# A four-layer GNN kernel: attention terms from weight-times-vector products, byte edge types, filter tiles moved between stages

## The edit

- Layer 0: the adjacency product takes replicated-float32 (fp32r) operands, the right-hand side as a high and a low part; the projection's eight float32 matmuls are spread between the counting matmuls, and two of them come after the degree.
- Layer 1: a block matrix of a_src and a_dst is multiplied with the weight matrix first, and the attention terms of the nodes come from eight matmuls with 16 columns. The projection of the nodes comes after chunk 0 of stage A, and its low part is made in round 0 of stage R.
- The edge types travel as bytes with the edge indices and are loaded once.
- The one-hot target rows (DT16) are made chunk by chunk within stage A.
- The low parts of the filter's hidden rows (and of its weights) are made on VectorE instead of GpSimd up to group 8.
- Stage A holds 12 filter tiles, stage R 20, and 8 come between layers 1 and 2. In layer 2 the first four filter loads are issued ahead, and late filter rows have four buffers.

```diff
-KP = 10
-FILTER_A = (0, 2, 5, 8, 11, 14, 17, 20, 22)
-FILTER_R = (22, 24, 26, 28, 30, 32, 34, 37, 40)
+KP = 8
+KT = 10
+FILTER_A = (0, 2, 3, 4, 6, 7, 8, 10, 12)
+FILTER_R = (12, 15, 17, 20, 22, 25, 27, 30, 32)
...
+        hWs = [EN[:, k].rearrange("p g n -> p (g n)").rearrange("p (h c) -> p h c", h=NH) for k in range(2)]
+        adjT = DT[:, 0].rearrange("p h e -> p (h e)")[:, 0:NH * N].rearrange("p (h n) -> p h n", h=NH)
+        A_sd = u(3420, KC * 2 * HD)
+        Wa = u(3484, KC, 2 * HD)
...
+        late = [W2S_16[:].bitcast(F32)[:, k * C:(k + 1) * C] for k in range(4)]
...
-            sp.wait_ge(sem("l0_hW_ps"), 1)
             if layers > 1:
+                load(sp, LW[:, 0:KC], d["L1_W"], "L1_Wn")
+                load(sp, V[:, 1], row(d["L1_gamma"]), "l1_affine")
+                load(sp, V[:, 2], row(d["L1_beta"]), "l1_affine")
+                sp.wait_ge(sem("l0_hW_ps"), 2)
                 load(sp, WN[:], d["L1_WT"], "L1_W")
-            if layers > 1:
-
-                sp.wait_ge(sem("x_done"), 1)
-                def types(i, b, wait):
-                    c = i * 2 + b
-                    if wait:
-                        sp.wait_ge(sem("l1a_onehots"), c - 1)
-                    sp.dma_start(typ[:, b], d["type_rows"][:, bass.ds(c * CE, CE)]).then_inc(sem(f"in_type{b}"), 16)
-                types(0, 0, False)
-                types(0, 1, False)
+                sp.wait_ge(sem("f_split"), 2)
                 rbf(0)
                 rbf(1)
-                sp.wait_ge(sem("l1_esd"), 1)
-                load(sp, V[:, 1], row(d["L1_gamma"]), "l1_affine")
-                load(sp, V[:, 2], row(d["L1_beta"]), "l1_affine")
+                sp.wait_ge(sem("x_done"), 1)
+                load(sp, typ, rows8[2].partition_broadcast(HD), "types")
                 rbf(2)
                 rbf(3)
...
-                    if c + 2 < NCH:
-                        types(c // 2 + 1, c % 2, True)
...
+                for t in range(4):
+                    filter_load(t)
+                rbf(KT)
+                rbf(KT + 1)
+                for t in range(KP * G, KT * G):
+                    filter_store(t)
                 for t in range(T):
-                    filter_load(t)
-                    if t % 8 == 0 and KP + 2 + t // 8 < NG:
-                        rbf(KP + 2 + t // 8)
+                    if t >= 4:
+                        filter_load(t)
+                    if t % 8 == 0 and KT + 2 + t // 8 < NG:
+                        rbf(KT + 2 + t // 8)
...
-                pool.wait_ge(sem("f_split_hi"), 1)
-                pool.tensor_tensor(WF2[:, 1], raw_f[:, 0], f(WF2[:, 0]), ALU.subtract).then_inc(sem("f_split"), 1)
-                pool.wait_ge(sem("f_split"), 1)
-                pool.tensor_tensor(BF2[32:33], raw_f[32:33, 1], f(BF2[32:33]), ALU.subtract).then_inc(sem("f_split"), 1)
-                for g in range(KP):
-                    filter_low(g)
...
+                    targets(g, g % 2, g >= 2)
+                    if g == 0:
+                        for late_g in range(KP, KT):
+                            filter_low(late_g)
+                    columns(g, g % 2, g >= 2)
...
+                act.wait_ge(sem("l1_wa_ps"), 1)
+                act.activation(Wa.rearrange("p a b -> p (a b)"), bank(2)[:, 64:128], ACT.Copy).then_inc(sem("l1_wa"), 1)
                 norm("n1")
+                act.preload_act_table_set("softplus")
                 transposed("n1", 3, hT)
+                act.wait_ge(sem("in_l2_weights"), 80)
+                filter_soft(0)
                 act.wait_ge(sem("l1_h_ps"), 1)
                 for h in range(NH):
                     act.activation(TAB[:, 0, 0, h], bank(5 + h), ACT.Copy).then_inc(sem("l1_tab_hi"), 1)
 
                 if layers > 2:
-                    act.preload_act_table_set("softplus")
-                    act.wait_ge(sem("in_l2_weights"), 80)
                     act.wait_ge(sem("in_ew"), 16)
-                    filter_soft(0)
...
+                for g in range(KP, KT):
+                    filter_soft(g)
+                act.preload_act_table_set("natural_log_exp_and_others")
                 norm("n1o")
+                for t in range(KP * G, KP * G + G):
+                    filter_evict(t)
             if layers > 2:
                 norm("n2")
                 act.preload_act_table_set("softplus")
+                for t in range(KP * G + G, KT * G):
+                    filter_evict(t)
...
+            def hW_part(n):
+
+                h, k = divmod(n, KC)
+                m = pe.matmul(bank(5 + h), hT[:, k, h * P:(h + 1) * P], WN[:, k], start=k == 0, stop=k == KC - 1)
+                if k == KC - 1:
+                    m.then_inc(sem("l0_hW_ps"), 1)
+
+            parts = 0
+            for i in range(T // 2 // G):
+                pe.wait_ge(sem("l0_onehots"), i + 1)
+                if i < T // 2 // G - 1:
+                    pe.wait_ge(sem("l0_sources"), i + 1)
+                for t in range(i * G, i * G + G):
+                    for k in range(2):
+                        for h in range(NH):
+                            m = pe.matmul(bank(h)[:, 0:N], EN16[:, t + k * (T // 2), h * P:(h + 1) * P],
+                                          SN16[k][:, t], start=t + k == 0, stop=t + k == T // 2)
+                if i == T // 2 // G - 1:
+                    m.then_inc(sem("l0_count"), 1)
+                if i == 0:
+                    pe.wait_ge(sem("turned"), 2 * TURNS.index("n0") + 2)
+                    pe.wait_ge(sem("in_L0_W"), 16)
+                if i in (0, 1, 2, 3, 5, 7):
+                    hW_part(parts)
+                    parts += 1
             pe.wait_ge(sem("l0_adj"), 1)
+            pe.wait_ge(sem("fills"), 1)
             for h in range(NH):
                 for k in range(NH):
-                    m = pe.matmul(bank(2)[:, h:h + 1], adjT[:, k, h * P:(h + 1) * P], one_col[:, 0:1],
+                    m = pe.matmul(bank(2)[:, 2 * h:2 * h + 2], adjT[:, k, h * P:(h + 1) * P], ones[:, 0:2],
                                   start=k == 0, stop=k == NH - 1)
             m.then_inc(sem("l0_deg"), 1)
-            pe.wait_ge(sem("l0_hW"), 1)
-            for h in range(NH):
-                for k in range(NH):
-                    m = pe.matmul(bank(h), adjT[:, k, h * P:(h + 1) * P], hW[:, k, :], start=k == 0, stop=k == NH - 1)
+            hW_part(6)
+            hW_part(7)
+            for part in range(2):
+                pe.wait_ge(sem("l0_hW"), part + 1)
+                for h in range(NH):
+                    for k in range(NH):
+                        m = pe.matmul(bank(h), adjT[:, k, h * P:(h + 1) * P], hWs[part][:, k, :],
+                                      start=part + k == 0, stop=part + k == NH)
             m.then_inc(sem("l0_ps"), 1)
+            if layers > 1:
+                pe.wait_ge(sem("in_L1_Wn"), 16)
+                pe.wait_ge(sem("l1_a"), 1)
+                for k in range(KC):
+                    for j in range(KC):
+                        m = pe.matmul(bank(2)[:, 64 + k * 2 * HD:64 + (k + 1) * 2 * HD], LW[:, j, k * P:(k + 1) * P],
+                                      A_sd[:, j * 2 * HD:(j + 1) * 2 * HD], start=j == 0, stop=j == KC - 1)
+                m.then_inc(sem("l1_wa_ps"), 1)
...
-                pe.wait_ge(sem("in_L1_W"), 16)
-                node_mm(5, hT, WN).then_inc(sem("l1_h_ps"), 1)
+                pe.wait_ge(sem("l1_wa"), 1)
+                for h in range(NH):
+                    for k in range(KC):
+                        m = pe.matmul(bank(2)[:, 128 + h * 2 * HD:128 + (h + 1) * 2 * HD], hT[:, k, h * P:(h + 1) * P],
+                                      Wa[:, k], start=k == 0, stop=k == KC - 1)
+                m.then_inc(sem("l1_es_ps"), 1)
                 pe.wait_ge(sem("in_l2_weights"), 80)
                 filter_hidden(0)
                 pe.wait_ge(sem("l1_esd"), 1)
-                pe.wait_ge(sem("l1_tab"), 1)
...
                     if c == 0:
+                        pe.wait_ge(sem("in_L1_W"), 16)
+                        node_mm(5, hT, WN).then_inc(sem("l1_h_ps"), 1)
                         filter_hidden(1)
...
+                for g in range(KP, KT):
+                    filter_hidden(g)
+                for t in range(KP * G, KT * G):
+                    filter_tile(t)
...
-            def targets(h):
-
-                for c in range(E // 2048):
-                    e = slice(c * 2048, (c + 1) * 2048)
-                    ts(DT16[h][:, e], dst_row[:, e], node_col[:, h:h + 1], None, ALU.is_equal)
-
+            dve.wait_ge(sem("l0_hW"), 1)
+            for h in range(NH):
+                last = stt(hWs[1][:, h], hW[:, h], dis[:, h:h + 1], f(hWs[0][:, h]), ALU.mult, ALU.subtract)
+            last.then_inc(sem("l0_hW"), 1)
             if layers > 1:
-                dve.wait_ge(sem("in_dst_row"), 16)
-                dve.wait_ge(sem("f_split"), 2)
-                targets(0)
+                dve.wait_ge(sem("in_l1_vectors"), 32)
```

(147 more changed lines are left out.)

38 lines of the change are left out of this document (16 added, 22 removed).

## The computation

```python
# layer 0
adj[rows, cols] = 1.0; deg = adj.sum(axis=1)
out = (dis[:, None] * adj * dis[None, :]) @ (h @ W.T + b)        # dis = rsqrt(deg)
# layer 1: attention, 8 heads of 64
h = (x @ W.T).reshape(n, 8, 64)
e = leaky_relu(einsum('ehd,hd->eh', h[src], a_src) + einsum('ehd,hd->eh', h[dst], a_dst), 0.2)
e = e * (1.0 + et_emb[edge_type]) * edge_weight[:, None]
e = exp(e - segment_max(e, dst)[dst])
alpha = e / (segment_sum(e, dst)[dst] + 1e-10)
out = layernorm(segment_sum(h[src] * alpha[:, :, None], dst) + x) * gamma + beta
# layer 2: every edge has a filter row, which depends on edge inputs alone
W = ((softplus(f_ij @ Wf1 + bf1) - log 2) @ Wf2 + bf2) * rcut_ij[:, None]
# ... products of gathered node rows with W, summed by node; then layer 3, an edge MLP
```

## Where the time went without the edit

| what | before |
|---|---|
| time, median of 3 runs | 1033.57 us (1030.89 to 1035.45) |
| the profiled execution | 1030.43 us, span 1028.6 us |
| busy: TensorE, VectorE, ScalarE, GpSimd | 921.8, 664.0, 447.7, 209.3 us |
| mean granted TensorE clock | 0.951 |

### Profiler output for the unedited kernel

The page is one execution under the profiler, slowest core; times in us unless marked ns, Lnnn a source line. Parts: engine busy times, 40 slices in busy tenths (PEclk is TensorE's granted clock), DMA queues, the critical chain, the costliest instruction groups (busy, mean ns, idle before and its releaser), DMA issues.

```text
span 1028.6 us, 13653 instructions
## 1 busy us (share of the span) xinstructions
PE 921.8 (90%) x5072; PEld 715.4 (70%) x5072; DVE 664.0 (65%) x1424; ACT 447.7 (44%) x795; POOL 209.3 (20%) x157
## 2 busy tenths in 40 slices
PE   5659799799995699999999589999999999999995
PEld 3426587688883577777776448888888888888862
DVE  8665778377777678888999646445555454554434
ACT  6325432244442567776766214333333433333321
POOL 1001100234355145675564000000000000000000
PEclk9868888899998799999999989999999999999998
DMA  7003311400000233333333010000000000030000
GB/s 256 2 13 138 120 67 65 155 1 1 1 1 1 75 103 115 104 114 112 113 103 103 33 49 22 10 11 11 17 16 11 11 11 11 11 133 1 1 1 20
DMA packets 26455, 55.04 MB, mean 54 GB/s; under 512 B 4094, under 2 KB 4626, under 8 KB 25366
## 3 DMA queue, kind: packets, MB, share of 16 engines
q1 hardware_dynamic: 26390, 54.18, 15.9%
HBM read 36.85 MB, written 17.32 MB: 53 GB/s over the span
## 4 chain that ended last, share of the span: by engine, by line
PE 44%; DVE 7%; ACT 1%; issue 0%; DVEq 0%
PE PS L1047 11%; PE PS L1063 6%; PE PS L1062 6%; PE PS L1064 6%; PE PS L758 4%; PE PS L759 4%; DVE MSG L1490 2%; PE PS L752 2%; PE PS L1049 1%; PE PS L1050 1%; DVE U L1482 1%; PE PS L1127 1%; PE PS L1116 1%; PE PS L1084 1%; DVE U L1477 1%; DVE U L1486 1%
## 5 line engine op out<-in xcount | busy, mean ns | idle before, releaser
L758 PE MATMUL PS<-MSG,EN 128*128 128x512 f32 x512 | 205.4, 401 | 15.3 <-DVE MSG L1490 14.8
L759 PE MATMUL PS<-MSG,EN 128*128 128x512 f32 x512 | 200.8, 392 | 0.0
L758 PEld LDWEIGHTS PS<-MSG,EN 128*128 128x128 f32 x512 | 96.6, 189 | 50.7 <-DVE MSG L1490 29.6
L759 PEld LDWEIGHTS PS<-MSG,EN 128*128 128x128 f32 x512 | 96.8, 189 | 19.3 <-issue 0.2
L713 ACT ACTIVATE MSG<-U 128x512 fp32r<-128x512 f32 x64 | 40.5, 632 | 157.1 <-DVE U L1595 157.1
L1590 DVE TENSOR_TENSOR HT<-U,HT 128x512 fp32r<-128x512 f32 x64 | 44.3, 692 | 97.8 <-ACT U L716 97.8
L1062 PE MATMUL PS<-W2S,HT 128*128 128x512 f32 x256 | 99.6, 389 | 0.0
L1063 PE MATMUL PS<-W2S,HT 128*128 128x512 f32 x256 | 99.6, 389 | 0.0
L1064 PE MATMUL PS<-W2S,HT 128*128 128x512 f32 x256 | 99.6, 389 | 0.0
L1590 DVE TENSOR_TENSOR MSG<-U,MSG 128x512 fp32r<-128x512 f32 x64 | 44.3, 693 | 82.5 <-ACT U L716 82.5
L497 POOL TENSOR_SCALAR EN<-node_row,src_col 128x256 fp32r<-128x256 f32 x64 | 72.1, 1143 | 86.5 <-PE PS L759 86.5
(11 more groups left out here) (282 smaller groups left out, 1849.8 us busy)
## 6 DMA issues: line engine op xcount, KB each, us to landing
WN<-l_filter_w SPq DMA_DIRECT2D x64, 256.0 KB, 2.6
l_filter_w<-WN SPq DMA_DIRECT2D x40, 256.0 KB, 2.0
l_filter_w<-U SPq DMA_DIRECT2D x24, 256.0 KB, 2.0
L<-in_ea64T SPq DMA_DIRECT2D x32, 128.0 KB, 2.7
WN<-in_L_WT SPq DMA_DIRECT2D x2, 1024.0 KB, 5.8
LW<-in_L_W1ab SPq DMA_DIRECT2D x1, 2048.0 KB, 7.9
WN<-in_L_W SPq DMA_DIRECT2D x2, 1024.0 KB, 5.4
LW<-in_L_W SPq DMA_DIRECT2D x1, 2048.0 KB, 10.2
```

The source lines that it names most:

```text
L758: pe.matmul(o, lhsT, hi, start=start, stop=False, skip_group_check=skip)
L759: return pe.matmul(o, lhsT, lo, start=False, stop=stop, skip_group_check=skip)
```

## Forecast, written ahead of the run

The prediction had VectorE set stage A's pace, with the steady loops keeping their work and only starting earlier. Minus 24 us (to stage A's end), plus 3 (stage R), minus 0.5 (between layers) gave about 1012, stated as 1011; range 1000 to 1022.

## Measured

The kernel now needs 1.2% less time.

The kernel after takes 1020.56 us (median of 4 runs, 1019.09 to 1021.91), the kernel before 1033.2 us (median of 4 runs beside it, one more than the three of its own table); the ratio is 0.9883, 95% interval 0.9864 to 0.9903. A second set of six runs of the same kernel gave 1020.12 us, 0.9899 (0.9879 to 0.9920). So the change brings 10 to 13 us (1.0 to 1.2 per cent) where 22.6 (2.2 per cent) were forecast: faster beyond the noise, at half the size, and inside the range of 1000 to 1022 us but close to its slow end. The profiled execution took 1019.66 us with a span of 1017.9 us at a mean granted clock of 0.955.

What follows compares the result with a forecast made beforehand.

Steps and rivals of the forecast that it cites:

- five low parts of 0.69 us and one of 1.3: Stage R: VectorE work for low parts and the table's low part, claimed to give back about 3 us.
- the terms between the layers: Between layers 1 and 2: norm held up 1.4 us, transposes 1.5, against a 2.74 us wait that goes; summed as minus 0.5.
- the step from 1012 to 1011 us: Whole kernel: the terms were summed to about 1012 us, and 1011 was stated as the forecast.
- Layer 0, forecast 5 us: Layer 0: adjacency product from 6.41 us to about 3.4, two projection matmuls off the path; 5 us taken.
- The 1.7 us for projection matmuls taken off the path: Layer 0: two projection matmuls leave the path, worth 1.7 us at most.
- The start of stage A, forecast 60 us: First attention matmul: from 78.1 us to near 60, through tiny matmuls for the terms and work shortened or moved ahead.
- Stage A, forecast to end at 92.5 us: Stage A: type waits and ten filter tiles go, VectorE sets the pace; end from 116.3 to near 92.5, minus 24 us.
- Stage R, forecast to give back 3 us: Stage R: about 3 us given back on VectorE for low parts and the table's low part.
- Between the layers, forecast about zero: Between layers 1 and 2: delays to norm and transposes offset the vanished wait for first filter rows, about zero.
- The wait for filter rows, priced at 2.74 us: Between layers 1 and 2: the 2.74 us wait for the first filter rows goes.

## Afterwards

### Why the prediction had the side right and the size twice too large

**The main cause of the outcome** is that stage A ends 18.4 us earlier: 16.1 us are there at its first attention matmul, since work ahead of it was shortened or moved into it, and the stage took this work in without getting longer (35.9 us against 38.2), since ten filter tiles and the waits for edge types had left it. Of the 18.4 us, 10.7 reach the end of the profiled execution: stage R gives back 5.8 and the stretch between the layers 5.2, and 3.3 are won elsewhere after stage A. That the stage doesn't get longer needs both parts: with the types put back it takes 43.8 us, with the filter tiles put back 43.9.

The parts count differently at the end. Byte types are the largest of those that were taken out one at a time: without them the whole is 5 to 7 us slower, because the types of chunk 2 then wait 11.2 us behind stores that stand behind the projection. Alone in the old kernel they gave nothing (0.9999, 0.9987 to 1.0012), as TensorE was busy for 38.18 of stage A's 38.19 us there. The move of the filter tiles is worth 2 to 6 us: with the tiles put back the ratio is 0.9938 instead of 0.9883 to 0.9899, but the profiled span only 2.2 us longer, and at the first gather of layer 2 the two kernels are level (334.48 and 334.20 us), as stage R and the gap are then 9.3 us shorter. The new attention terms bring 1 to 3 us, hardly resolved, and the move of the low parts nothing that was resolved. Layer 0's point is 3.3 to 4.2 us earlier in all eight traces that have its new form; neither it nor the move of the target rows was taken out by itself.

The range of 1000 to 1022 us held by its width. Every term missed the same way, too good, and the sum had gaps of its own: five low parts of 0.69 us and one of 1.3 make 4.8 us for stage R and went in as 3, the terms between the layers make +0.2 and went in as -0.5, and the step from 1012 to 1011 us has no term.

**Layer 0, forecast 5 us, measured 3.6 (3.3 to 4.2 over eight traces).** The product shrank from 6.41 to 2.4 us of matmuls, more than was said (3.4), but it now waits for the scaled rows and their low part (start 42.22 against 41.25 us). The 1.7 us for projection matmuls taken off the path did not come: the counting matmuls, with the other six between them, ended about when they did before (VectorE reads the counts at 36.55 us in three of the traces and at 35.97 in five, against 36.10).

**The start of stage A, forecast 60 us, measured 62.01.** The mechanism was right: small matmuls instead of a 10.15 us projection and VectorE's sums behind it. But an early start was only partly a gain. The projection stands in stage A afterwards (8.61 us), and VectorE loses 4.83 us to it. With the old terms the first attention matmul came 8.5 us later and stage A ended only 2.3 us later.

**Stage A, forecast to end at 92.5 us, measured 97.91.** The forecast let VectorE's waits for edge types (18.7 us in all) and ten filter tiles go, and did not ask which of the two held the old stage. The waits were slack under a full TensorE: with byte types alone they became 17.0 us of waits for TensorE, and nothing was faster. The new pace was rightly VectorE's, but undersized. The forecast had 29 us for chunks and 4 for the stall behind the projection, from a start at 60; seven chunks of 3.84 us (not 3.6), three low parts of 0.6 us that were booked nowhere, waits of 4.83 and 1.71 us, and the last reductions of 0.7 make the 35.9 us, from a start at 62.

**Stage R, forecast to give back 3 us, measured 5.8 up to the last digit.** Low parts and the table's low part cost 1.45 us net in round 0 (2.4 us of work, 1.0 of it made up by one operation that took 0.69 us instead of 1.65). From the second digit to the third it lost 2.1 us, 1.5 of them in a longer wait for TensorE's matmuls (4.46 us against 2.98), which now stand behind three filter tiles where the old schedule had two. That these tiles are the cause is read from the order; with all tiles at their old places this wait was 2.82 us and the stage 4.1 us shorter. The forecast counted VectorE's instructions and no tile. A wait just ahead of layer 1's loop, where two tiles stand instead of three, was 2.0 us shorter, 1.4 of it net.

**Between the layers, forecast about zero, measured 5.2 us lost.** This is the step that failed most. The forecast set 1.4 us for the norm and 1.5 for the transposes against 2.74 us for the first filter rows. The norm's wait for ScalarE grew by 1.9 us, for softplus and a 1.28 us table load ahead of it. What the forecast left out: GpSimd's one-hot work, which used to start before the loop's end (316.01 with the end at 322.43), now waited for a low part and started at 314.71 with the end at 308.31; VectorE's norm beside it lost another 2.0 us (two operations of line L1223 took 1.98 us, where the same two took 1.42 before). Then two filter tiles held the transposes 2.3 us. From the transposes to the first gather 1.0 us came back, as the transposes took 1.07 us instead of 1.97 and the projection 2.02 instead of 2.61, at the higher clock behind the tiles. The wait for filter rows, priced at 2.74 us, gave back 0.5, since VectorE then waited 2.24 us for ScalarE ahead of the first scatter. With the filler left out the stretch took 21.8 us instead of 25.9.

The Trainium skill, "ScalarE: Activation LUTs", section "What ACT_TABLE_LOAD costs", puts a switch at 1283 ns for the load and about 1380 ns for a drain. The load of 1.28 us agrees; the drain doesn't show here: the load ends at 314.68 and the next activation starts at 314.70.

The Trainium skill, "GPSIMD Engine Reference", section "1. Specifications", says that GpSimd shares its SBUF interfaces with VectorE and names VectorE operations with two SBUF inputs as contending. The norm's two-input multiplications (L1223) agree: 1.98 us against 1.42. But its two-input addition (L1225), also beside GpSimd's work, took 1.23 us as against 1.22, and a one-input operation 0.54 instead of 0.17, so here the slowdown doesn't go by the number of inputs alone. With the filler left out GpSimd's work came earlier, and VectorE's busy time in the stretch fell from 16.46 to 14.43 us; that is the 2.0 us, though no run took the overlap away alone.

**Would the filler have been better left out?** Without it the stretch was 4.1 us shorter, although the clock fell to 0.61 there and the next projection took 1.7 us longer, and the span of the profiled execution was 1014.8 us, 3.1 less. But the other three executions took 1021.08 to 1022.93 us, and the timed ratio, 0.9890, is that of the changed kernel. What lengthened those three was not traced. So it stays open whether leaving the filler out, or computing it there in another order, is a gain.

### What to carry to other kernels

Before a wait of one engine is booked as a gain, look whether another engine is busy through the whole stage: a wait for a DMA under a full TensorE only changes its releaser when the DMA goes. Work moved out of a full stage is worth what the next place charges for it: price each move at both ends, with the instructions that an in-order engine must pass first. And an instruction put ahead of a norm on ScalarE's in-order stream makes that norm wait for everything that the instruction waits for, small matmuls at half clock included: 3.80 us of wait in a norm where the same kernel had 0.64 in another execution.

### What the runs showed of the hardware that was not expected

The 32 small float32 matmuls of the weight-times-vector products took 3.64 us at a granted clock of 1.00 (2.4 GHz) and 6.84 us at 0.50 (1.2 GHz) in two executions of one kernel, and 3.3 us of that were still there at the first attention matmul. The work ahead was the same, but in the second the clock had fallen already in the last four matmuls ahead of them (2.07 us instead of 1.20). In two of the kernels with another part changed the same products took 3.98 and 5.00 us. The granted clock of one short stretch can so differ from run to run; the two spans differ by 3.6 us.

The Trainium skill, "TensorE: Matmul & The Clock Gate", section "What's actually happening", describes just these two levels, released by activity. The two levels agree with the traces; what released or withdrew the higher one they don't show, as the work ahead was the same.
